# Diagonal score chunks computed from their own block on, the blocks above taken from moved transposes

### Which function is being tuned?

```python
N, D = 4096, 512
h = relu(layernorm(x))
g = h @ edge_w
e = g @ g.T                              # 4096 x 4096, symmetric
e = where(adj > 0, e, -9e15)
att = softmax(h @ node_w, axis=0) * softmax(e, axis=1)
x = x + (adj * att) @ (h @ weight) + bias
h = relu(layernorm(x))
x = x + relu((adj @ h) @ weight1)
```

### What was edited?

For tiles in super rows 0 to 5, the diagonal chunk is computed only from the tile's own block on: tile `t = i % 4` leaves out the first `t` blocks. Tiles 0 to 2 of a super row now move the rest of that chunk, the `3 - t` blocks behind their own: raw copy, transposes of these blocks, copy, and store. Tiles 1 to 3 load the missing `t` blocks in one DMA (`load_mirror`), and VectorE masks them in an instruction of its own, with a ninth column in `chunk_max`. Super rows 6 and 7 are as before.

```diff
+MIRRORED_TO = 5
...
+def mirrored(i):
+    return i % SUPER if i // SUPER <= MIRRORED_TO else 0
+
+def first_moved(i):
+    R = i // SUPER
+    return R if R <= MIRRORED_TO and i % SUPER < SUPER - 1 else R + 1
...
 def is_moved(i, c):
-    return c > i // SUPER
+    return c >= first_moved(i)
+
+def moved_blocks(i, c):
+    return range(i % SUPER + 1 if c == i // SUPER else 0, BPC)
...
         @block.sync
+            def load_mirror(i):
+                c = i // SUPER
+                for r in range(c * SUPER, i):
+                    m = moved(r, c)
+                    sp.wait_ge(scoresT_out[moved_slot(m)], (moved_before(m) + 1) * 16)
+                sp.wait_ge(pT_lo_made, (i - 1) * CHUNKS + c + 1)
+                width = mirrored(i) * P
+                sp.dma_start(probs[:, c * CW:c * CW + width], scores_dram[i, :, c * CW:c * CW + width]).then_inc(mirror_in, 16)
...
             def store_scoresT(i, c):
-                sp.dma_start(scores_dram[c * BPC:(c + 1) * BPC, :, i * P:(i + 1) * P].rearrange("b p n -> p b n"),
-                              scoresT_sb[:, moved_slot(m)]).then_inc(scoresT_out[moved_slot(m)], 16)
+                b = moved_blocks(i, c)[0]
+                sp.dma_start(scores_dram[c * BPC + b:(c + 1) * BPC, :, i * P:(i + 1) * P].rearrange("b p n -> p b n"),
+                              scoresT_sb[:, moved_slot(m), b:BPC]).then_inc(scoresT_out[moved_slot(m)], 16)
...
-                for c in range(i // SUPER + 1 if i != 1 else 3, CHUNKS):
+                for c in range(first_moved(i) if i != 1 else 3, CHUNKS):
                     store_scoresT(i, c)
                 for c in range(CHUNKS):
                     transpose_probs(i, c)
                     if c == H1_AFTER and i >= 2:
                         transpose_h1(i - 2)
...
                     if i + 1 < TILES and c < (i + 1) // SUPER:
                         load_scores(i + 1, c)
+                    if mirrored(i + 1) and c == (i + 1) // SUPER:
+                        load_mirror(i + 1)
...
         @block.scalar, step(i)
-                for c in range(R + 1 if i != 1 else BPC, CHUNKS):
+                for c in range(first_moved(i) if i != 1 else BPC, CHUNKS):
                     raw_of(i, c)
-                    if c > R + 1:
+                    if c > first_moved(i):
                         copy_scoresT(i, c - 1)
...
+                if i == 0:
+                    raw_of(1, 0)
                 p_hi_of(i, 2)
                 if i == 0:
                     raw_of(1, 1)
+                    copy_scoresT(1, 0)
...
         @block.vector
+            def mask_mirror(i):
+                c = i // SUPER
+                width = mirrored(i) * P
+                n = sum(mirrored(r) > 0 for r in range(i))
+                piece = probs[:, c * CW:c * CW + width]
+                dve.wait_ge(mirror_in, (n + 1) * 16)
+                dve.wait_ge(penalty_made, i * QUARTERS + c // 2 + 1)
+                nc.vector.tensor_tensor_reduce(piece, piece, penalty[:, c // 2 % 2, c % 2 * CW:c % 2 * CW + width],
+                                               1.0, -3.0e38, ALU.add, ALU.max, chunk_max[:, CHUNKS:CHUNKS + 1]).then_inc(mirror_masked, 1)
...
                     mask_scores(i, c)
+                    if c == R and mirrored(i):
+                        mask_mirror(i)
...
         @block.tensor
-                product(score_ps[n % SCORE_BANKS], lambda a, k: (gT_hi, gT_lo)[a][:, k, i * P:(i + 1) * P],
-                        lambda b, k: (gT_hi, gT_lo)[b][:, k, c * CW:(c + 1) * CW], score_done)
+                a = mirrored(i) * P if c == i // SUPER else 0
+                product(score_ps[n % SCORE_BANKS][:, a:CW], lambda h, k: (gT_hi, gT_lo)[h][:, k, i * P:(i + 1) * P],
+                        lambda h, k: (gT_hi, gT_lo)[h][:, k, c * CW + a:(c + 1) * CW], score_done)
...
                 transposed(scoresT_ps[m % 2], lambda b: raw[:, b * P:(b + 1) * P], scoresT_done,
+                           moved_blocks(i, c))
...
                     make_scores(i, c)
-                    if c > R + 1:
+                    if c > first_moved(i):
                         transpose_scores(i, c - 1)
```

More of the change, by code:

```diff
@@ L65, in computed_at, with moved_total @@
     return i, n + i // SUPER
+def mirrored(i):
[3 more added lines that the diff above has]
+    return R if R <= MIRRORED_TO and i % SUPER < SUPER - 1 else R + 1
 def moved(i, c):
-    R = i // SUPER
-    return sum(CHUNKS - 1 - r // SUPER for r in range(i)) + c - R - 1
+    return sum(CHUNKS - first_moved(r) for r in range(i)) + c - first_moved(i)
 def is_moved(i, c):
-    return c > i // SUPER
+    return c >= first_moved(i)
+def moved_blocks(i, c):
+    return range(i % SUPER + 1 if c == i // SUPER else 0, BPC)
+def moved_total():
+    return moved(TILES, first_moved(TILES))
 def moved_slot(m):
@@ L82, in moved_at @@
 def moved_at(m):
-    return next(i for i in range(TILES) if moved(i + 1, (i + 1) // SUPER + 1) > m)
+    return next(i for i in range(TILES) if moved(i + 1, first_moved(i + 1)) > m)
 def moved_before(m):
@@ L182, in build_program @@
         rstd = sb("rstd", [P, GT], f32)
-        chunk_max = sb("chunk_max", [P, CHUNKS], f32)
+        chunk_max = sb("chunk_max", [P, CHUNKS + 1], f32)
         row_max = sb("row_max", [P, 1], f32)
@@ L279, in build_program @@
         masked = sem("masked")
+        mirror_in = sem("mirror_in")
+        mirror_masked = sem("mirror_masked")
         raw_made = sem("raw_made")
@@ L421, in step @@
                         transpose_h1(i - 2)
-                    if i == 0 and c in (4, 5):
+                    if i == 0 and c in (3, 4, 5):
                         store_scoresT(1, c - 3)
@@ L615, in raw_of @@
                 wait_from(act, scoresT_done, m)
-                nc.scalar.activation(raw, score_ps[computed(i, c) % SCORE_BANKS], ACT.Copy).then_inc(raw_made, 1)
+                a = moved_blocks(i, c)[0] * P
+                nc.scalar.activation(raw[:, a:CW], score_ps[computed(i, c) % SCORE_BANKS][:, a:CW],
+                                     ACT.Copy).then_inc(raw_made, 1)
             def copy_scoresT(i, c):
@@ L621, in copy_scoresT @@
                 wait_from(act, scoresT_out[moved_slot(m)], moved_before(m) * 16)
-                nc.scalar.activation(scoresT_sb[:, moved_slot(m)].rearrange("p b n -> p (b n)"), scoresT_ps[m % 2],
-                                     ACT.Copy).then_inc(scoresT_made, 1)
+                b = moved_blocks(i, c)[0]
+                nc.scalar.activation(scoresT_sb[:, moved_slot(m), b:BPC].rearrange("p b n -> p (b n)"),
+                                     scoresT_ps[m % 2][:, b * P:CW], ACT.Copy).then_inc(scoresT_made, 1)
             def stage_free(i, c):
@@ L631, in stage_free @@
                     if slot == RAW:
-                        act.wait_ge(scoresT_done, sum(CHUNKS - 1 - r // SUPER for r in range(TILES)))
+                        act.wait_ge(scoresT_done, moved_total())
                     if slot in (MOVED, MOVED + 1):
                         act.wait_ge(scoresT_out[slot - MOVED],
-                                    16 * sum(moved_slot(m) == slot - MOVED for m in range(moved(row, row // SUPER + 1))))
+                                    16 * sum(moved_slot(m) == slot - MOVED for m in range(moved(row, first_moved(row)))))
                 elif before[1] == "h1":
@@ L891, in make_penalty @@
                 wait_from(dve, masked, (n - 1) * 2)
+                wait_from(dve, mirror_masked, sum(mirrored(r) > 0 and r * QUARTERS + r // SUPER // 2 <= n - 2 for r in range(i + 1)))
                 nc.vector.tensor_scalar(penalty[:, q % 2], adj_16[:, q % 2], 0.0,
@@ L909, in mask_scores @@
                 dve.wait_ge(penalty_made, i * QUARTERS + c // 2 + 1)
-                nc.vector.tensor_tensor_reduce(piece, piece if c < R else score_ps[computed(i, c) % SCORE_BANKS],
-                                               penalty[:, c // 2 % 2, c % 2 * CW:(c % 2 + 1) * CW],
+                a = mirrored(i) * P if c == R else 0
+                nc.vector.tensor_tensor_reduce(piece[:, a:CW],
+                                               piece if c < R else score_ps[computed(i, c) % SCORE_BANKS][:, a:CW],
+                                               penalty[:, c // 2 % 2, c % 2 * CW + a:(c % 2 + 1) * CW],
                                                1.0, -3.0e38, ALU.add, ALU.max, chunk_max[:, c:c + 1]).then_inc(masked, 1)
@@ L996, in step @@
                 dve.wait_ge(masked, i * CHUNKS + CHUNKS)
-                nc.vector.tensor_reduce(out=row_max[:, :], in_=chunk_max[:, :], axis=AX.X, op=ALU.max).then_inc(max_step, 1)
+                wait_from(dve, mirror_masked, sum(mirrored(r) > 0 for r in range(i + 1)))
+                nc.vector.tensor_reduce(out=row_max[:, :], in_=chunk_max[:, 0:CHUNKS + (mirrored(i) > 0)], axis=AX.X, op=ALU.max).then_inc(max_step, 1)
                 dve.wait_ge(max_step, i * 2 + 1)
@@ L1031, in step @@
                         mask_scores(1, c)
```

(9 more changed lines are left out.)

### What does the profiler show before the change?

How to read it: one execution, slowest core, us unless ns; L and a number is a source line. 1 busy time by engine, 2 the same in 40 slices (tenths; PEclk the granted TensorE clock), 3 DMA queues, 4 the chain that set the end, 5 groups by cost and what they waited for, 6 DMA issues and landing times.

```text
span 1840.7 us, 23504 instructions
## 1 busy us (share of the span) xinstructions
PE 1802.6 (98%) x8582; PEld 853.3 (46%) x8582; DVE 988.1 (54%) x2067; ACT 714.8 (39%) x1094; POOL 67.9 (4%) x80
## 2 busy tenths in 40 slices
PE   6999979999999999999999999999999999999999
PEld 3444534444444444444444444444444444444444
DVE  7766365565566556766566676776761333330000
ACT  3322364444444445544554545554530322320000
POOL 0000000000000000000000000000000000000000
PEclk9999989999999999999999999999999999999999
DMA  4112176777777777888788898999999999999300
GB/s 174 47 43 75 58 178 163 185 186 184 184 183 194 202 191 188 199 223 202 189 192 212 200 231 209 248 222 236 217 183 251 307 318 316 312 308 239 98 17 23
DMA packets 563385, 349.01 MB, mean 190 GB/s; under 512 B 444753, under 2 KB 502097, under 8 KB 550993
## 3 DMA queue, kind: packets, MB, share of 16 engines
q1 hardware_dynamic: 563280, 347.68, 74.5%
HBM read 158.86 MB, written 79.69 MB: 130 GB/s over the span
## 4 chain that ended last, share of the span: by engine, by line
PE 88%; DVE 4%; issue 2%; ACT 2%; DMA 2%; SPq 2%; POOL 0%; DVEq 0%; ACTq 0%; POOLq 0%
PE banks L1098 31%; PE banks L1179 30%; PE banks L1223 24%; PE banks L1104 3%; ACT probs L609 1%; SPq L383 1%; DVE shared L759 1%; DVE probs L918 1%; DMA probs<-scores_scratch 1%; DMA arena<-shared 1%; DVE probs L910 0%; DVE stats L779 0%; SPq L389 0%; ACT shared L646 0%; DVE scoresT_sb L759 0%
## 5 line engine op out<-in xcount | busy, mean ns | idle before, releaser
L1179 PE MATMUL banks<-s_hi,arena 128*128 128x512 f16 x2048 | 623.6, 379 | 0.0
L1179 PE MATMUL banks<-s_lo,arena 128*128 128x512 f16 x1024 | 388.1, 379 | 0.0
L1179 PEld LDWEIGHTS banks<-s_hi,arena 128*128 128x128 f16 x2048 | 200.5, 98 | 236.0 <-issue 0.5
L1098 PE MATMUL banks<-gT_lo,gT_hi 128*128 128x512 f16 x576 | 219.3, 381 | 0.0
L1098 PE MATMUL banks<-gT_hi 128*128 128x512 f16 x576 | 219.3, 381 | 0.0
L1098 PE MATMUL banks<-gT_hi,gT_lo 128*128 128x512 f16 x576 | 219.3, 381 | 0.0
L910 DVE CUSTOM_DVE_ANT_0 probs<-banks,shared 128x512 f32<-128x512 f32 x144 | 99.0, 691 | 200.9 <-PE banks L1098 198.8
L759 DVE SCALAR_TENSOR_TENSOR shared<-probs,shared 128x512 f16<-128x512 f32 x236 | 168.5, 719 | 69.8 <-ACT shared L646 69.7
L646 ACT ACTIVATE shared<-probs 128x512 f16<-128x512 f32 x236 | 145.3, 624 | 141.2 <-DMA arena<-shared 126.1
L1223 PE MATMUL banks<-gT_hi,arena 128*128 128x512 f16 x512 | 194.0, 379 | 0.0
L1223 PE MATMUL banks<-gT_lo,arena 128*128 128x512 f16 x512 | 194.0, 379 | 0.0
(11 more groups left out here) (96 smaller groups left out, 1660.8 us busy)
## 6 DMA issues: line engine op xcount, KB each, us to landing
arena<-in_adj SPq DMA_DIRECT2D x64, 1024.0 KB, 6.2
s_lo<-in_adj SPq DMA_DIRECT2D x32, 1024.0 KB, 9.6
scores_scratch<-scoresT_sb SPq DMA_DIRECT2D x112, 256.0 KB, 2.3
probs<-scores_scratch SPq DMA_DIRECT2D x112, 256.0 KB, 3.5
adj_scratch<-shared SPq DMA_DIRECT2D x64, 256.0 KB, 5.6
adj_scratch<-shared SPq DMA_DIRECT2D x32, 512.0 KB, 5.2
arena<-in_x SPq DMA_DIRECT2D x8, 1024.0 KB, 5.5
x_sb<-in_x SPq DMA_DIRECT2D x32, 256.0 KB, 3.6
```

The lines of the kernel that those rows point to most:

```text
L1098: last = nc.tensor.matmul(bank, stationary(a, k), moving(b, k), start=(k == 0 and n == 0), stop=(k == KD - 1 and n == 2))
L1179: last = nc.tensor.matmul(att_ps[i % 2], pT[:, c, h, b, :], s[:, j, :], start=(j == 0 and m == 0), stop=(j == TILES - 1 and m == 2))
```

### What were the times without the change?

| what | value |
|---|---|
| median of three runs | 1843.73 us |
| the profiled execution, its own time | 1842.49 us |
| its span | 1840.7 us |
| PE busy | 1802.6 us (98%) |
| DVE busy | 988.1 us (54%) |
| ACT busy | 714.8 us (39%) |
| DMA queues, share of 16 engines' span | 74.5% |
| chain that ended last, PE's share | 88% |

### Faster or slower?

The changed kernel takes 1840.01 us (median of 20 runs, 1833.30 to 1843.34) against 1844.06 us before (20 runs, 1840.38 to 1849.42). The forecast was 13 us. The two profiled executions, on which the readings of traces rest, took 1842.49 us before and 1840.54 after, 1.95 us apart.

A forecast was written before the change was run, and what follows sets the result against it. TensorE, busy for all 40.00 us of both stretches, was taken as the bound. Removed work less added transposes: net 15.4 to 19.3 us; middle 17.5 less 4.5 for waits and start gives 13 us, so 1830.5 us, range 1823 to 1840.

The forecast's parts named there:

- Removed work: TensorE, diagonal score products of super rows 0 to 5: 23.2 us of matmuls dropped, 19.3 if the shortest run at transpose pitch.
- Added transposes: TensorE, six more blocks to transpose in each of six super rows: 36 x 0.108 = 3.9 us added.
- Waits in super rows 4 and 5: First transposes, where TensorE now comes earlier than VectorE's masks and raw copies: about 3 us taken off.
- The start: Super rows 0 and 1, serial and given more copies: 1.5 us taken off.
- The strongest way to the other side: Mirror load on SyncE lands late, holds VectorE; TensorE waits over 1 us in 18 mirrored rows; about 1849 us; slower 0.08.

### Why was the prediction wrong?

The kernel came out 5.2 us faster (0.9964 to 0.9980 of before), not 13. The direction and the work were right; the term of the waits was mis-sized, and by less that of the start.

**Removed work: right.** 23.2 us of matmuls were to go if 128 columns cost a quarter of 512, 19.3 if the shortest products kept the transposes' pace. They cost a quarter, 0.0556 us, and super row 1, which had next to no waits, saved 3.18 us net of its transposes, against 3.24 by the sum. With only the products shortened and nothing moved the kernel took 1824.2 us, 19.0 us less than before.

**Added transposes: right.** 36 blocks at 0.108 us are 3.9 us. With all that is moved but full products, super rows 1 to 3, which had no waits to speak of, took 0.65 to 0.67 us more each, six blocks at 0.11 us. That kernel took 1851.5 us, 7.2 us more than before; its profiled execution took 8.4 us more: the 3.9 of the transposes, 2.8 in tiles 0 and 1, 3.7 in super row 5, less 2.0 elsewhere.

**Waits in super rows 4 and 5: the step that failed.** The sum took off 3 us, for these two super rows, and nothing for super rows 0 to 3. I had seen the mechanism, VectorE late from the previous tile, at one tile boundary, and took it for a matter of the late super rows. That boundary was tile 23's, a mild one: VectorE's residual sum began 1.7 us behind the tile's first score matmul there, and 2.9, 3.7 and 3.5 us behind in tiles 20 to 22; and a fourth tile of a super row asks late, 5.8 us in, not within the 3.9 to 4.5 us of the prediction. The trace before shows VectorE 0.7 to 3.9 us late at every tile from tile 2 to 27; this cost next to nothing while the first transposes of a tile came after three products. In the changed kernel's profiled execution TensorE waited for raw copies 11 times in tiles 2 to 23, 10.1 us, where it had waited once for 0.2 us. From a tile's first score matmul to the first product with the supports, these tiles together take 15.5 us more than their matmuls and transposes at full pace, and took 1.5 more before: 14 us lost, with a piece at the lower clock behind the longest wait, 8.3 of them in super rows 4 and 5 and 5.7 in super rows 0 to 3. (These are single executions, 1.95 us apart; over 20 runs of each kernel the gain is 5.2 us, so the usual loss is likely some us smaller.)

**The main cause, by runs.** Most of the gain is given back because TensorE asks for a tile's first raw copy before VectorE has finished the tile before: one product earlier because the diagonal chunk is moved too, and up to 1.9 us earlier because it is shortened. With the same moves and full products, or with shortened products and no moves, tiles 2 to 23 took 5.5 us above this work; with both, 15.5, and 1.5 before. With VectorE's 2.28 us search over the adjacency matrix moved from ahead of a tile's last splits to behind a later mask, the waits between 290 and 880 us fell from 4.2 to 0.3 us; that kernel took 1836.8 us. The shortening alone is worth -19.0 us and the moving alone +7.2, together -5.2: 6.6 us, give or take 4, arise from their meeting. In super row 5 the waits cost more than the saving: its tiles' scores with their transposes took 3.9 us longer than before, and with the change in super rows 0 to 4 only the kernel took 1835.4 us.

**The start: 3.2 us, not 1.5.** The 1.5 us for longer waits in tiles 0 and 1 rested on no row. These tiles took 74.63 us instead of 71.45, and 74.7 to 75.1 in the other kernels that also move their first chunk, but 71.0 with the products shortened alone. That it is the moving is shown; how the 3 us divide between longer waits (11.2 against 10.2 us for raw copies) and the lower clock behind them (granted 0.90 against 0.93 from 192 to 263 us) was only read from the traces.

**The strongest way to the other side: refuted as the main cause.** It was that the load of the missing blocks lands late and holds VectorE. VectorE's mask of those blocks followed the mask before it without a gap in all 18 tiles that have one, and without the loads TensorE still waited 8.6 us in tiles 2 to 23. The kernel without them took 1836.0 us, so that a few us hang on them stays open; this was not separated further.

**Left open.** In super rows 4 and 5 nothing was tried on the wait ahead of VectorE's last split; in tile 22 the trace shows it behind ScalarE's half of the split, and that behind a DMA transpose. Nor was a kernel run that shortens the products and moves the diagonal chunk, but transposes it one product later: by this account the next thing to try, and not shown.

### What carries over to other kernels?

An engine that bounds the time and loses work arrives earlier everywhere behind it; before counting the saving, read for each repetition, not for one, how late its supplier is and how much of that lateness the removed work used to hide. Moving the first handover of a stage from the third product to the second, and shortening the products ahead of it, both spend slack that no list of waits shows, because nothing waited for it yet; either alone cost 4 us here in tiles 2 to 23, the two together 14. Where a part of the range has the least slack, price it alone: there the change can cost more than it saves.

### What did the runs show of the hardware?

One wait cost nearly twice its length: in tile 20 TensorE idled for 2.3 us by the starts of its matmuls (2.14 by the profile) and then ran matmuls of 512 columns 0.43 us apart for about 3.5 us, with the granted clock at 0.57 over that window, which lost 1.75 us more. An idle gap of 1.92 us in tile 22 had no such piece behind it. The length of the gap does not tell the two cases apart: in the kernel without the loads, a longer gap kept the full clock (1.00 in the 3 us behind it), and a shorter one was followed by the lower level (0.52 from 1174 to 1177 us).

```profile
1141.87 0.66 PE L1157 MATMUL banks<-ident,shared 128*128 128x128 f32 x4 [2.59 <-ACT shared L651]
...
1172.96 0.66 PE L1157 MATMUL banks<-ident,shared 128*128 128x128 f32 x4 [1.94 <-ACT shared L651]
```

The Trainium skill, TensorE: Matmul & The Clock Gate, section "What's actually happening", names 1.2 GHz for the array after idling and 2.4 GHz when busy; the spacing of 0.43 against 0.215 us agrees with these two levels.
